# Another order of copies, masks and position rows in the first expert layer of a small vision transformer

### What is the reference?

```python
tidx = best_c * TPC + local_best                  # one of 64 experts for each token
h = jnp.einsum('nd,nhd->nh', xf, Wd[tidx])
hn = jax.nn.sigmoid(h)
idx = jnp.clip((hn * GRID).astype(jnp.int32), 0, GRID - 1)
base = jnp.take_along_axis(spline_bases[tidx], idx[..., None], axis=-1)[..., 0]
slope = jnp.take_along_axis(spline_slopes[tidx], idx[..., None], axis=-1)[..., 0]
local_pos = hn * GRID - idx.astype(h.dtype)
hs = base + slope * local_pos
y = jnp.einsum('nh,ndh->nd', hs, Wu[tidx]) * scale[tidx][:, None]
return x + y.reshape(B, S, D)
```

### What was edited?

The late windows are copied into the lower buffer ahead of the merge, and the mask of the merge leaves their slots to it; it is made from a row that TensorE adds up. The registers with the next group's window starts are loaded during the present group's first copy. The position rows are made and copied out right behind the sort instead of inside the second layer. The cells are worked from the highest to the lowest, and the mask of a cell is one ScalarE pass from the sigmoid, kept as 32-bit integers; VectorE's passes that made the cell number are gone, and GpSimd works out the position in the cell during the loop. The table of the sigmoid is loaded by an instruction of its own. TensorE gets products without use (24, 10 and 5). Five of the nine unpermuting tiles are made ahead of the second layer's upper copies.

```diff
+        below = [B[i][:, 0:N].bitcast(I32) for i in range(2)]
+        late_slots = sgT[0:E0, :]
...
+        def cell_place(n):
+            return (n + 2) % 4 * 1024
...
 # TensorE, expert_windows
+                    if p == 0 and g == 2:
+                        pe.wait_ge(S["posrow_ready"], 1)
...
-                    if p == 1 and g == 5:
-                        position_rows(2048)
+                    if p == 0 and g == 7:
+                        pe.wait_ge(S["late_slots"], 1)
+                        pe.wait_ge(S["posrow_ready"], 1)
+                        for c0, c1 in ((0, 512), (512, 1024), (1024, N)):
+                            last = nc.tensor.matmul(ps[:, 2048 + c0:2048 + c1], oneb[0:E0, :], late_slots[:, c0:c1], start=True, stop=True)
+                        post(last, "late_row_ps")
...
             route_and_sort(E0, 0, 2, lambda: spare_products(17))
+            pe.wait_ge(S["pairs_ready"], 1)
+            position_rows((3072, 512))
...
-            pe.wait_ge(S["hn_ready"], 1)
+            pe.wait_ge(S["upper_made"], 1)
             n = 0
-            for g in range(GRID):
+            for g in reversed(range(GRID)):
                 for c in range(3):
+                    if n == 2:
+                        pe.wait_ge(S["win_copied"], (HG + LG) * GRP)
+                        pe.wait_ge(S["upper_copied"], HG * GRP)
...
+            pe.wait_ge(S["tab_used"], 3 * GRID - 6)
+            for _ in range(24):
+                nc.tensor.matmul(ps[:, 2048:2560], oneb[:], zb[:], start=True, stop=True)
             pe.wait_ge(S["hs_ready"], 1)
             pe.wait_ge(S["in_wu"], 16)
             expert_windows(wu, ov_wu, 1)
-            pe.wait_ge(S["win_copied"], 2 * (HG + LG) * GRP)
+            spare_products(10)
+            pe.wait_ge(S["merged"], 2)
             columns_to_rows(0)
+            spare_products(5)
             pe.wait_ge(S["accs_copied"], 1)
...
 # ScalarE, copy_windows
+                firsts = [g * GRP for g in range(HG)] + [E0 + g * GRP for g in range(LG)]
+                at = window_starts(act, firsts[0], GRP)
                 for g in range(HG + LG):
-                    if g == HG and p == 1:
-                        posrow(0, 2048)
-                    if g == HG:
-                        act.wait_ge(S["merged"], p + 1)
-                    at = window_starts(act, g * GRP if g < HG else E0 + (g - HG) * GRP, GRP)
                     act.wait_ge(S["win_ps"], p * (HG + LG) + g + 1)
                     for i in range(GRP):
                         o = (g % 2) * 512 + i * 128
-                        ins = nc.scalar.activation(B[5][:, bass.ds(at[i], 128)], ps[:, o:o + 128], ACT.Copy)
-                        done(act, ins, "win_copied")
+                        post(nc.scalar.activation(B[5][:, bass.ds(at[i], 128)], ps[:, o:o + 128], ACT.Copy), "win_copied")
+                        if i == 0 and g + 1 < HG + LG:
+                            following = window_starts(act, firsts[g + 1], GRP)
+                        act.wait_ge(S["win_copied"], count["win_copied"])
+                    at = following
...
 # ScalarE, behind the sort
+            posrow(0, (3072, 512))
             copy_windows(0)
-            done(act, nc.scalar.activation(B[5][:, 0:N], B[5][:, 0:N], ACT.Sigmoid), "hn_ready")
-            post(nc.scalar.activation(B[2][:, 0:N], B[5][:, 0:N], ACT.Copy, scale=float(GRID)), "u_ready")
+            nc.scalar.activation(table_seen[:, 0:1], C["one"], ACT.Sigmoid)
             for c in range(3):
                 act.wait_ge(S["tab_ps"], c + 1)
-                o = c * 1024
+                o = cell_place(c)
                 post(nc.scalar.activation(picked[:, :, c * 384:(c + 1) * 384],
                                           ps[:, o:o + 1024].rearrange("p (v n) -> p v n", v=2)[:, :, 0:384], ACT.Copy), "first_cells")
-            act.wait_ge(S["cell_ready"], 1)
-            for g in range(1, GRID):
-                if g >= 3:
-                    act.wait_ge(S["tab_used"], 3 * (g - 2))
-                post(nc.scalar.activation(masks[:, g % 2, :], B[1][:, 0:N], ACT.Relu, bias=C["from_cell"][:, g:g + 1]), "mask_ready")
+            act.wait_ge(S["merged"], 1)
+            done(act, nc.scalar.activation(B[5][:, 0:N], B[5][:, 0:N], ACT.Sigmoid), "hn_ready")
+            up_to_15 = B[2][:, 0:N].bitcast(I32)
+            for k in range(1, GRID):
+                if k >= 3:
+                    act.wait_ge(S["tab_used"], 3 * (k - 2))
+                g = GRID - 1 - k
+                post(nc.scalar.activation(below[k % 2], B[5][:, 0:N], ACT.Relu, scale=-float(GRID * 2 ** 24),
+                                          bias=C["cell_end"][:, g:g + 1]), "mask_ready")
+                if k == 1:
+                    done(act, nc.scalar.activation(up_to_15, B[5][:, 0:N], ACT.Relu, scale=-float(GRID), bias=C["fifteen"]), "cell_ready")
+                if k == 2:
+                    post(nc.scalar.activation(B[2][:, 0:N], up_to_15, ACT.Copy, scale=-1.0 / GRID, bias=15.0 / GRID), "u_ready")
...
 # GpSimd
+            pool.wait_ge(S["u_ready"], 1)
+            done(pool, nc.gpsimd.tensor_tensor(frac, h, near, ALU.subtract), "pool_step")
+            done(pool, nc.gpsimd.tensor_scalar(near, frac, 0.0, 1.0 / GRID, ALU.is_lt, ALU.mult), "pool_step")
+            post(nc.gpsimd.tensor_tensor(frac, frac, near, ALU.add), "frac_ready")
...
 # VectorE, route
+                    step(nc.vector.tensor_scalar(small[0:E, 13:14], small[0:E, 1:2], 128.0, None, ALU.add))
+                    post(nc.vector.scalar_tensor_tensor(late_slots, C["slot"][0:E, :], small[0:E, 13:14], ohs[0:E, :],
+                                                        ALU.is_ge, ALU.mult), "late_slots")
...
 # VectorE, copy_upper
+                at = window_starts(dve, E0 // 2, GRP)
                 for g in range(HG):
-                    at = window_starts(dve, E0 // 2 + g * GRP, GRP)
                     dve.wait_ge(S["upper_ps"], p * HG + g + 1)
                     for i in range(GRP):
                         o = (2 + g % 2) * 512 + i * 128
-                        done(dve, nc.vector.tensor_copy(B5u[:, bass.ds(at[i], 128)], ps[:, o:o + 128]), "upper_copied")
-                    if p == 0:
-                        c = slice(512 * g, 512 * g + 512)
-                        dve.wait_ge(S["tab_low"], g + 1)
-                        last = nc.vector.tensor_tensor(tab_lo[:, c], tab[:, c], tab_lo[:, c], ALU.subtract)
-                        if g == HG - 1:
-                            post(last, "tab_split")
-                dve.wait_ge(S["win_copied"], (p * (HG + LG) + HG) * GRP)
+                        post(nc.vector.tensor_copy(B5u[:, bass.ds(at[i], 128)], ps[:, o:o + 128]), "upper_copied")
+                        if i == 0 and g + 1 < HG:
+                            following = window_starts(dve, E0 // 2 + (g + 1) * GRP, GRP)
+                        dve.wait_ge(S["upper_copied"], count["upper_copied"])
+                    at = following
+                    if p == 0 and g < 5:
+                        split_table(3 + g)
+                    if p == 0 and g == 5:
+                        dve.wait_ge(S["late_row_ps"], 1)
+                        post(nc.vector.scalar_tensor_tensor(upper[:], C["slot"], srow[:, E0 // 2:E0 // 2 + 1], ps[:, 2048:2048 + N],
+                                                            ALU.is_ge, ALU.is_gt), "upper_made")
+                dve.wait_ge(S["win_copied"], (p + 1) * (HG + LG) * GRP)
                 post(nc.vector.copy_predicated(B[5][:, 0:N], upper[:], B5u[:, 0:N]), "merged")
...
 # VectorE, the cells
-            dve.wait_ge(S["hn_ready"], 1)
-            u, lp, cell, fl = B[2][:, 0:N], B[4][:, 0:N], B[0][:, 0:N].bitcast(I32), B[1][:, 0:N]
-            step(nc.vector.tensor_scalar(cell, B[5][:, 0:N], float(GRID), None, ALU.mult))
-            step(nc.vector.tensor_copy(lp, cell))
-            dve.wait_ge(S["u_ready"], 1)
-            step(nc.vector.tensor_tensor(fl, lp, u, ALU.is_gt))
-            done(dve, nc.vector.tensor_tensor(fl, lp, fl, ALU.subtract), "cell_ready")
-            step(nc.vector.scalar_tensor_tensor(lp, fl, float(GRID - 1), u, ALU.min, ALU.subtract))
...
-                    post(nc.vector.copy_predicated(dst, m[:, c * 384:(c + 1) * 384].unsqueeze(1).to_broadcast([128, 2, 384]), src), "tab_used")
+                    m = below[k % 2][:, c * 384:(c + 1) * 384]
+                    post(nc.vector.copy_predicated(dst, m.unsqueeze(1).to_broadcast([128, 2, 384]), src), "tab_used")
...
-            step(nc.vector.tensor_tensor(lp, lp, picked[:, 1, :], ALU.mult))
-            done(dve, nc.vector.tensor_tensor(lp, picked[:, 0, :], lp, ALU.subtract), "hs_ready")
-            copy_upper(1)
-            dve.wait_ge(S["ov0_ready"], 2)
-            make_unperm(0)
+            dve.wait_ge(S["frac_ready"], 1)
+            step(nc.vector.scalar_tensor_tensor(frac, picked[:, 1, :], float(GRID), frac, ALU.mult, ALU.mult))
```

(80 more changed lines are left out.)

### Where does the old version spend its time?

One profiled execution on the slowest core, in us unless ns is written; L12 is line 12 of the kernel. 1 busy time (PEld: TensorE's weight loads), 2 busy tenths in 40 slices (PEclk: granted clock), 3 DMA queues, 4 the chain that ended last, 5 costly groups with the idle time before them and its releaser, 6 DMA issues.

```text
span 570.2 us, 12072 instructions
## 1 busy us (share of the span) xinstructions
PE 469.9 (82%) x4809; PEld 322.5 (57%) x4809; DVE 401.4 (70%) x1020; ACT 209.2 (37%) x435; POOL 45.8 (8%) x85
## 2 busy tenths in 40 slices
PE   7989778698658859599998787799654799999996
PEld 3555444357612229597654343456444667699996
DVE  0469997696759983736546998899999856324474
ACT  1136612255374414412543242334113453234520
POOL 0020021003000000012000000000010230100012
PEclk9999989999969978879999899989787799999999
DMA  8997000000030000000300000000000160000001
GB/s 261 433 393 166 1 1 2 0 1 2 2 111 0 1 1 2 1 2 18 132 2 1 1 2 1 2 3 2 1 4 1 39 260 1 1 1 1 2 1 43
DMA packets 5784, 27.07 MB, mean 47 GB/s; under 512 B 865, under 2 KB 3553, under 8 KB 4833
## 3 DMA queue, kind: packets, MB, share of 16 engines
q1 hardware_dynamic: 5728, 26.30, 13.1%
HBM read 25.70 MB, written 0.59 MB: 46 GB/s over the span
## 4 chain that ended last, share of the span: by engine, by line
DVE 40%; PE 40%; issue 10%; ACT 4%; DMA 2%; POOL 1%; SPq 1%; DVEq 1%; ACTq 0%; POOLq 0%
PE ps L636 6%; PE ps L1000 5%; DVE regA L1801 5%; DVE lower L1878 4%; DVE k L1876 4%; PE ps L743 4%; PE ps L621 3%; PE ps L744 3%; DVE regA L1749 3%; PE ps L1012 2%; PE ps L659 2%; DVE regA L1783 2%; DMA regA<-in_patches 2%; DVE HA L1425 2%; PE ps L965 1%
## 5 line engine op out<-in xcount | busy, mean ns | idle before, releaser
L1801 DVE SCALAR_TENSOR_TENSOR regA<-ps,regW 128x384 f32<-128x384 f32 x96 | 49.1, 553 | 15.8 <-ACT regW L1186 14.8
L743 PE MATMUL ps<-regW 128*128 128x384 f32 x96 | 43.1, 531 | 15.3 <-DVE regA L1801 13.0
L1186 ACT ACTIVATE regW<-ps 128x384 f32<-128x384 f32 x48 | 23.6, 492 | 73.3 <-PE ps L744 73.3
L1783 DVE COPY_PREDICATED regA<-masks,ps 128x768 f32<-128x768 uint8 x45 | 40.5, 1020 | 0.2 <-DVE ball L1770 0.2
L659 PE MATMUL ps<-ball,regW 128*128 x256 | 33.3, 294 | 8.8 <-DVE ball L1787 6.1
L744 PE MATMUL ps<-regW 128*128 128x384 f32 x96 | 40.0, 499 | 0.0
L659 PEld LDWEIGHTS ps<-ball,regW 128*128 128x128 f32 x256 | 32.2, 206 | 10.1 <-issue 10.0
L690 PE MATMUL ps<-ohs,regA 128*128 128x384 bf16 x96 | 25.1, 345 | 15.2 <-ACT ball L1157 9.8
L1144 ACT ACTIVATE ball<-ps 128x128 f32 x80 | 22.2, 278 | 38.1 <-PE ps L659 20.4
L2023 DVE TENSOR_TENSOR regA<-ps,regA 128x512 f32<-128x512 f32 x16 | 11.1, 692 | 34.2 <-ACT regA L1316 34.2
L1749 DVE COPY regA<-ps 128x128 f32 x64 | 18.7, 291 | 20.3 <-PE ps L659 11.9
(11 more groups left out here) (305 smaller groups left out, 925.9 us busy)
## 6 DMA issues: line engine op xcount, KB each, us to landing
regW<-in_w SPq DMA_DIRECT2D x3, 2048.0 KB, 7.9
regW<-in_wd SPq DMA_DIRECT2D x1, 4096.0 KB, 18.9
regW<-in_wu SPq DMA_DIRECT2D x1, 4096.0 KB, 29.1
regA<-in_tab SPq DMA_DIRECT2D x2, 1024.0 KB, 18.8
regW<-in_qkw SPq DMA_DIRECT2D x1, 1544.0 KB, 6.2
regA<-in_patches SPq DMA_DIRECT2D x1, 1296.0 KB, 10.5
regA<-in_patches SPq DMA_DIRECT2D x1, 972.0 KB, 12.3
cst<-in_consts SPq DMA_DIRECT2D x1, 877.5 KB, 9.4
```

What stands on the lines that cost most here:

```text
L743: nc.tensor.matmul(unit_at(n, 0, 384), w[:, HD + 1:TURNS], x, start=True, stop=True)
L1783: post(nc.vector.copy_predicated(dst, m[:, c * 384:(c + 1) * 384].unsqueeze(1).to_broadcast([128, 2, 384]), src), "tab_used")
L1801: ins = nc.vector.scalar_tensor_tensor(featT[:, r % 6, low, :, 0 if side else 33:32 if side else 65], unit_at(n, 1, 384).rearrange("p (c t ...
```

### What were the times without the change?

| what | before |
|---|---|
| time, median of 3 runs | 571.24 us |
| profiled execution: its time, and the span of its trace | 572.11 us, 570.2 us |
| TensorE busy, VectorE busy, ScalarE busy, GpSimd busy | 469.9, 401.4, 209.2, 45.8 us |
| first window product of the first expert layer | at 134.63 us |
| first masked copy of the cell loop, and its last end | at 168.66, 209.17 us |
| first window product of the second layer | at 212.48 us |
| first product of the unsort | at 243.71 us |
| ACT_TABLE_LOAD ahead of the sigmoid, and the sigmoid over 1152 columns | 1.28, 1.16 us |
| one copy of a first cell, one mask (both ScalarE) | 0.81, 1.25 us |

### What happened to the run time?

Run time went down by 2.7%.

The changed kernel takes 556.59 us (median of 4 runs, 555.20 to 556.93), against 570.52 us for the kernel before in the same comparison (median of 4 runs, 569.32 to 574.08). The ratio is 0.9728, with a 95% interval of 0.9691 to 0.9765: 13 to 18 us less. The profiled execution has a span of 553.4 us, against 570.2.

What follows compares the result with a forecast made beforehand. The prediction took a chain of ScalarE and VectorE hand-overs, with TensorE often idle and then slow, to bound this stretch. 6 us ahead of the loop plus 8 in second layer and unsort, 14 off 571.2, gave 557 us, range 551 to 564.

Steps and rivals of the forecast that it cites:

- Ahead of the cell loop: First merge to first selecting copy, 13.8 us before: late copies overlap VectorE's copies, so the loop starts 6 us earlier.
- The loop unchanged: Cell loop: stays at 40.5 us, with GpSimd's fraction and the later masks fitting under it.
- The rival that four-byte masks would slow each masked copy to 1.3 us: Cell loop: 45 copies go from 0.9 to 1.3 us, adding 18 us, about 575 us; chance of slower 0.03.
- Late copies in the second layer: Second layer, behind the merge: the late copies leave the chain, about 3.9 us.
- Position rows: Second layer, up to the unsort: the position rows go out of it, 2.0 us.
- The tiles: Second layer: five unpermuting tiles ahead of the upper copies count against the gain, hidden by TensorE's own pace.
- The clock: Second layer and unsort: spare products keep it near full, worth about 2 us in windows, 1 in transposes, 2 in unsort.
- tiles, hand-overs and new waits: Second layer and unsort: deductions from the gains, leaving a sum of 9, less 1 for new waits.

### Why was the prediction right?

The change brings 14 us (570.52 to 556.59 us, ratio 0.9728), and it was forecast at 14. The gain lies in one stretch of the trace, from the first window product of the first expert layer to the head of the next layer: 124.0 us before, 107.1 after. The main cause is that four kinds of waiting left the chain of hand-overs that ran through this stretch. Taking them back one at a time makes the stretch 4.7 us longer for the late copies put behind the merge again (560.88 us), 4.5 for the position rows and the unpermuting tiles put back into the second layer (561.62 us), 4.0 for leaving out the products that hold TensorE's clock (559.88 us), and 2.5 for the cell numbers and masks made in the old way (558.07 us). These losses add to 15.6 of the 16.9 us in the traces; by the medians to 14.1 of 13.9. Neither sum is an exact account, since the losses overlap: 1.3 of the 4.5 us are the clock's too.

One part of the change was not tried alone, the window starts loaded ahead of time. The traces show about what it is worth: from the end of the merge to the end of the late copies 3.97 and 3.91 us pass in the two layers of the kernel before, and 3.30 us in both layers of the changed kernel with the late copies put back behind the merge, where the starts are still loaded ahead. That is about 0.6 us a layer.

Point by point:

- **Ahead of the cell loop: forecast 6 us, measured 7.1** (34.0 to 26.9 us). The path was right: late copies, table load, three first-cell copies, sigmoid and one mask on ScalarE set the loop's start. Put back alone, the late copies cost 3.75 us of it, and the cell numbers and masks in the old way 2.6.
- **The loop unchanged: right.** 40.50 us before, 40.63 after. The rival that four-byte masks would slow each masked copy to 1.3 us and the kernel to 575 us falls: both kinds of mask keep the pace of 0.90 us a copy. GpSimd's three passes (2.64, 4.10 and 2.64 us) end at 174.7 us, far ahead of the loop's end at 202.3.
- **Late copies in the second layer: forecast 3.9 us, measured 1.0.** This term was oversized. The forecast took the copies out of the chain but left the merge where it was; the merge (1.44 us) only moves behind them, and the copies still follow the last window products.
- **Position rows: forecast 2.0 us, measured 2.1.** The size was right: with the rows back in the second layer the merge starts 2.1 us later, 1.5 by TensorE's products and the rest by ScalarE's copy of the rows ahead of its late copies. The tiles had the wrong sign: five unpermuting tiles made early were booked as a cost to be hidden, but made late they hold up the unsort by 1.1 us. The clock, lost in that run, makes up the rest of its 4.5 us.
- **The clock: forecast 5 us, measured 4.0 when the products are left out of the changed kernel, and 4.9 when they alone are added to the kernel before** (by the medians 3.3 us, 559.88 against 556.59, and 2.8 us, 569.52 against 572.35). The mechanism was right. In the kernel before TensorE is idle for 6.05 us ahead of the second layer and 5.83 us ahead of the transposes, and the granted clock is 0.50 (1.2 of 2.4 GHz) in what follows; in the kernel after it is 1.00 there. The Trainium skill (TensorE: Matmul & The Clock Gate, Part 1) says that the lower rate is the default and activity releases it; the traces agree, with 0.50 at the end of these waits and 1.00 after some work.

The two waits in TensorE's timeline of the kernel before (the idle time ahead in brackets):

```profile
212.48 8.31 PE L659 MATMUL ps<-ball,regW 128*128 x48 [6.05 <-DVE ball L1787]
...
240.25 2.18 PE L667 MATMUL ps<-cst,ball 128*128 128x128 f32 x9 [5.83 <-ACT ball L1144]
```

That the total came out so close is partly luck. For the second layer and the unsort the forecast counted 10.9 us of gains and took 2.9 off for tiles, hand-overs and new waits, 8 in all; the traces show 10.0. The late copies were 2.9 us too large, and what was taken off made up for it: no run prices it, and the tiles in it were a gain of 1.1 us. And the two traces lie 3 us further apart than the medians. The mechanism was read rightly; of the shares, the late copies' in the second layer was wrong.

### What carries over to other kernels?

Price work that leaves a chain by what then ends last, not by its own length: eight copies, 3.1 us together, were worth 3.75 us where other work ran beside them, and 1.0 us where a merge had to follow. Work that depends on nothing new, such as position rows, belongs in the first place where its engines idle; the rows' products cost nothing behind the sort, where TensorE stood idle for 2.1 us, and inside a full row of products they put off what followed by 2.1 us. Products without use pay when they fill the wait just ahead of a row of small products, but they have to come near its end: in the kernel before, five in the last wait kept the unsort at full rate, while ten that ended 3.70 us ahead of the transposes left them slow (2.18 us); in the kernel after ten ended 1.74 us ahead, and the transposes took 1.20 us.

### What was not expected of the hardware?

The length of a half-rate spell is not fixed by the wait ahead of it. After the same 6.05 us without a product, the clock came back after 5.6 us of work in the kernel before (at 218.1 us) and after 3.4 us in the changed kernel without the products (at 210.0 us). The stretch of the kernel before in which it came back:

```profile
218.00:220.00 2.00, 2.00 (x19) 2.00 (x19) 0.58 (x2) 1.11 (x4) 0.00 (x0) 0.97 0.00 0
```

The Trainium skill (TensorE: Matmul & The Clock Gate, Part 1) calls the number of slow products at a kernel's start variable from run to run; these two traces show such a spread in mid-kernel, between two kernels that differ.

Nor does the length of a short wait alone decide whether the clock falls. After 2.74 us without a product the transposes ran at full rate (1.20 us, in the changed kernel with the late copies put back behind the merge), after 2.33 us at the lower one (2.05 us, with the position rows and tiles put back into the second layer). So a loss of about 1 us by the clock, read from one trace, need not be there in the next execution.

A half-rate spell also appeared where none had been: in one execution (the kernel before with the products added) the clock stood at 0.55 and 0.59 in the first window products, 136 to 140 us, in code that is the same in the kernel before, and after the same 2.13 us without a product, behind which the kernel before stayed at 1.00. This spell cost 1.2 us, as much as some of the effects looked for, so the stages of the traces, each with its clock, separate the parts better than the medians.
